# Macaron layer (FFN, retention, FFN): scales of the two FFN quantizations taken from the centred rows, rstd applied to the FFN's sum

**Profiler page.** One profiled execution on the slowest core, in us unless ns is written; L12 is line 12 of the kernel. 1 busy time (PEld: TensorE's weight loads), 2 busy tenths in 40 slices (PEclk: granted clock), 3 DMA queues, 4 the chain that ended last, 5 costly groups with the idle time before them and its releaser, 6 DMA issues.

```text
span 481.1 us, 8190 instructions; the slowest of 8 cores (475.1 to 481.1 us)
## 1 busy us (share of the span) xinstructions
PE 432.2 (90%) x2410; PEld 215.1 (45%) x2456; DVE 343.1 (71%) x657; ACT 190.1 (40%) x270; POOL 256.0 (53%) x328
## 2 busy tenths in 40 slices
PE   0226799999999899999999999999999999999997
PEld 0113354545544435454544545454545455454443
DVE  3886866477888859688686858585947476745784
ACT  1547265236441081607062433516242443614310
POOL 0888765325567654564647455646362534426243
PEclk9999899999999999999999999999999999999999
DMA  7999999954353393535453533645161424244234
GB/s 213 314 182 175 186 163 187 159 101 85 93 110 65 98 199 89 129 60 134 77 141 65 151 71 88 89 88 83 34 96 31 89 45 87 49 62 67 88 110 175
DMA packets 99595, 54.47 MB, mean 113 GB/s; under 512 B 88800, under 2 KB 89056, under 8 KB 99552
## 3 DMA queue, kind: packets, MB, share of 16 engines
q1 hardware_dynamic: 94128, 43.43, 40.1%
q0 software_dynamic: 5280, 10.49, 14.5%
q10 hardware_dynamic: 144, 0.03, 0.0%
HBM read 34.28 MB, written 8.39 MB: 89 GB/s over the span
## 4 chain that ended last, share of the span: by engine, by line
PE 57%; DVE 19%; issue 9%; ACT 5%; DMA 4%; POOL 3%; DVEq 1%; SPq 1%; POOLq 0%; ACTq 0%
PE p L837 49%; DVE arena L445 3%; DMA arena<-arena 3%; DVE arena L533 2%; ACT arena L700 2%; DVE arena L455 2%; DVE p L430 2%; PE p L958 2%; DVE arena L460 1%; PE pstate L938 1%; DMA arena<-wf 1%; PE p L866 1%; POOL arena L1127 1%; DVE arena L485 1%; ACT arena L728 1%
## 5 line engine op out<-in xcount | busy, mean ns | idle before, releaser
L837 PE MATMUL p<-arena 128*128 128x512 bf16 x1667 | 373.0, 379 | 6.8 <-DVE arena L495 1.6
L837 PEld LDWEIGHTS p<-arena 128*128 128x128 bf16 x1712 | 165.1, 98 | 200.1 <-issue 9.5
L445 DVE BATCH_NORM_STATS2 arena<-arena 128x6 f32<-128x512 f32 x96 | 66.4, 692 | 9.8 <-DVE arena L447 2.2
L688 ACT ACTIVATE arena<-arena 128x1024 bf16<-128x1024 f32 x16 | 19.9, 1241 | 129.6 <-POOL arena L1115 129.6
L1155 POOL TENSOR_TENSOR arena<-arena 128x1024 bf16<-128x1024 fp8e4 x16 | 34.3, 2142 | 46.8 <-DVE arena L460 46.8
L700 ACT ACTIVATE arena<-p,arena 128x128 bf16<-128x128 f32 x128 | 46.3, 471 | 20.3 <-POOL arena L1128 20.3
L524 DVE TENSOR_TENSOR arena<-p,arena 128x1024 bf16<-128x1024 f32 x16 | 19.6, 1222 | 40.2 <-PE p L837 39.7
L455 DVE TENSOR_REDUCE arena<-arena 128x32 f32<-128x1024 f32 x29 | 35.2, 1215 | 17.7 <-ACT arena L679 9.7
L938 PE MATMUL pstate<-arena 128*128 128x128 bf16 x168 | 15.9, 256 | 34.2 <-POOL arena L1091 27.2
L1148 POOL TENSOR_TENSOR arena<-arena 128x1024 bf16<-128x1024 fp8e4 x16 | 30.5, 1908 | 29.4 <-DVE arena L460 29.4
L460 DVE SCALAR_TENSOR_TENSOR arena<-arena 128x1024 fp8e4<-128x1024 f32 x29 | 37.2, 1284 | 3.4 <-DVE arena L459 0.5
(11 more groups left out here) (57 smaller groups left out, 413.2 us busy)
## 6 DMA issues: line engine op xcount, KB each, us to landing
arena<-x SPq DMA_DIRECT2D x16, 512.0 KB, 4.6
out<-arena SPq DMA_DIRECT2D x15, 512.0 KB, 2.7
arena<-wf SPq DMA_DIRECT2D x8, 512.0 KB, 10.7
arena<-wk POOLq DMA_DIRECT2D x2, 1024.0 KB, 19.3
arena<-wq POOLq DMA_DIRECT2D x2, 1024.0 KB, 29.8
arena<-wg POOLq DMA_DIRECT2D x2, 1024.0 KB, 38.8
arena<-wv POOLq DMA_DIRECT2D x2, 1024.0 KB, 39.9
arena<-wo POOLq DMA_DIRECT2D x2, 1024.0 KB, 32.0
```

The lines of the kernel that those rows point to most:

```text
L445: step(e.bn_stats(bn_ln[:, n, 6 * half:6 * half + 6], x[:, 512 * half:512 * half + 512]))
L837: last = e.matmul(pair[:, half * 512:half * 512 + 512], lhs[:, kc, :], w[:, kc, half * 512:half * 512 + 512], start=(kc == 0), stop=(kc == ...
```

**Timings so far.**

| what | value |
|---|---|
| three timed executions | 480.3, 481.54 and 483.41 us; median 481.54 us |
| span of the profiled execution (core 0, the slowest of 8) | 481.1 us; its own time is not listed apart from the three |
| spans of all cores | 475.1 to 481.1 us; granted TensorE clock 0.993 to 1.000 of full speed |
| TensorE busy | 432.2 us, 90% |
| VectorE busy | 343.1 us, 71% |
| GpSimd busy | 256.0 us, 53% |
| ScalarE busy | 190.1 us, 40% |
| chain that ended last | PE 57%, DVE 19%, issue 9%, ACT 5%, DMA 4%, POOL 3% |
| largest lines of the chain | L837 PE 49%, L445 DVE 3%, L533 DVE 2%, L455 DVE 2%, L460 DVE 1% |

**Reference program.**

```python
def _layernorm(x, axis=-1, eps=1e-5):
    m = jnp.mean(x, axis=axis, keepdims=True)
    v = jnp.var(x, axis=axis, keepdims=True)
    return (x - m) / jnp.sqrt(v + eps)
...
def _mx_quantize(t, eps=1e-30):            # blocks of 32, FP6 E2M3 grid, largest value 7.5
    rows, K = t.shape
    blocks = t.reshape(rows, K // BLOCK_SIZE, BLOCK_SIZE)
    scales = jnp.maximum(jnp.max(jnp.abs(blocks), axis=-1) / FP6_E2M3_MAX, eps)
    q = _nearest_on_grid(blocks / scales[..., None], _GRID)
    return (q, scales)
...
xq, xs = _mx_quantize(x2)
wq, ws = _mx_quantize(w2)
xd = (xq * xs[..., None]).reshape(x2.shape)
wd = (wq * ws[..., None]).reshape(w2.shape)
out = xd @ wd.T + bias
...
x = L0_attn_X
x = x + 0.5 * _L0_ffn_ref(_layernorm(x, axis=-1), L0_ffn_weight, L0_ffn_bias)
x = x + _L0_attn_ref(_layernorm(x, axis=-1), L0_attn_Wq, L0_attn_Wk, L0_attn_Wv, L0_attn_W_G, L0_attn_W_O)
x = x + 0.5 * _L0_ffn_ref(_layernorm(x, axis=-1), L0_ffn_weight, L0_ffn_bias)
```

**Modification.** VectorE's two steps of the quantization that read a per-row factor of GpSimd (7.5 scaled, times rstd; and minus rstd) now read constants, so codes and scales describe the centred row before division by its deviation. GpSimd makes rstd alone, in two steps and without the two factors. The addition of the FFN's sum to the row becomes one instruction that multiplies the sum by rstd per row and adds the row. It waits in addition for rstd's semaphore. The column of `sm` that holds the temporary of rstd moves.

```diff
--- before.py
+++ after.py
@@ -451,13 +451,12 @@
             e.wait_ge(sem["ld_x%d" % (c % XR)], 16 * (c // XR + 1))
             stats(0, c, "v_st1")
 
-        def quant(n, c, xc, amax, scl, rs, y8, small, done):
+        def quant(xc, amax, scl, rs, y8, done):
             step(e.tensor_reduce(amax.unsqueeze(2), b32(xc), AX, ALU.max,
                                  apply_absolute_value=True))
-            e.wait_ge(sem[small], c + 1)
-            step(e.tensor_scalar(scl, amax, sm[:, n, c, 1:2], FLOOR, ALU.mult, ALU.max))
+            step(e.tensor_scalar(scl, amax, R7_5, FLOOR, ALU.mult, ALU.max))
             step(e.reciprocal(rs, scl))
-            e.scalar_tensor_tensor(b32(y8), b32(xc), sm[:, n, c, 2:3], bc32(rs),
+            e.scalar_tensor_tensor(b32(y8), b32(xc), -1.0, bc32(rs),
                                    ALU.mult, ALU.mult, saturate=False
                                    ).then_inc(sem[done], 1)
 
@@ -467,23 +466,23 @@
             if c >= 2:
                 e.wait_ge(sem["g_xd1"], c - 1)
             if c < 3:
-                quant(0, c, xc1_sb[p], x_amax[c], q1_scl[p], x_rs[c], y81_sb[p],
-                      "g_sm1", "v_q1")
+                quant(xc1_sb[p], x_amax[c], q1_scl[p], x_rs[c], y81_sb[p], "v_q1")
             else:
-                quant(0, c, xc1_sb[p], q1_amax[p], q1_scl[p], q1_rs[p], y81_sb[p],
-                      "g_sm1", "v_q1")
+                quant(xc1_sb[p], q1_amax[p], q1_scl[p], q1_rs[p], y81_sb[p], "v_q1")
 
         def q2(c):
             e.wait_ge(sem["s_xc2"], c + 1)
             if c >= 1:
                 e.wait_ge(sem["g_xd2"], c)
-            quant(2, c, xc2_sb, q2_amax, q2_scl, q2_rs, y82_sb, "g_sm3", "v_q2")
+            quant(xc2_sb, q2_amax, q2_scl, q2_rs, y82_sb, "v_q2")
 
         def ev1(c):
             e.wait_ge(sem["t_f1"], c + 1)
+            e.wait_ge(sem["g_sm1"], c + 1)
             e.wait_ge(sem["g_b1"], c + 1)
-            e.tensor_tensor(x_sb[c % XR], pair_of("f1", c)[:], x_sb[c % XR], ALU.add
-                            ).then_inc(sem["v_ev1"], 1)
+            e.scalar_tensor_tensor(x_sb[c % XR], pair_of("f1", c)[:], sm[:, 0, c, 0:1],
+                                   x_sb[c % XR], ALU.mult, ALU.add
+                                   ).then_inc(sem["v_ev1"], 1)
 
         def st2(c):
             e.wait_ge(sem["v_ev1"], c + 1)
@@ -501,9 +500,11 @@
 
         def ev2(c):
             e.wait_ge(sem["t_f2"], c + 1)
+            e.wait_ge(sem["g_sm3"], c + 1)
             e.wait_ge(sem["g_b2"], c + 1)
-            e.tensor_tensor(x_sb[c % XR], pair_of("f2", c)[:], x_sb[c % XR], ALU.add
-                            ).then_inc(sem["v_ev2"], 1)
+            e.scalar_tensor_tensor(x_sb[c % XR], pair_of("f2", c)[:], sm[:, 2, c, 0:1],
+                                   x_sb[c % XR], ALU.mult, ALU.add
+                                   ).then_inc(sem["v_ev2"], 1)
 
         def mask(c):
             if c == 0:
@@ -645,13 +646,14 @@
         ev2(13)
         ev2(14)
 
+        e.wait_ge(sem["g_sm3"], NC)
         e.wait_ge(sem["g_b2"], NC)
         for half in range(2):
             hs = slice(512 * half, 512 * half + 512)
             e.wait_ge(sem["t_last"], half + 1)
-            e.tensor_tensor(x_sb[(NC - 1) % XR][:, hs], pair_of("f2", NC - 1)[:, hs],
-                            x_sb[(NC - 1) % XR][:, hs], ALU.add
-                            ).then_inc(sem["v_last"], 1)
+            e.scalar_tensor_tensor(x_sb[(NC - 1) % XR][:, hs], pair_of("f2", NC - 1)[:, hs],
+                                   sm[:, 2, NC - 1, 0:1], x_sb[(NC - 1) % XR][:, hs],
+                                   ALU.mult, ALU.add).then_inc(sem["v_last"], 1)
 
 
     def prog_scalar(e):
@@ -686,7 +688,7 @@
             elif c >= 1:
                 e.wait_ge(sem["t_tb"], TURN_NO["t%d" % (c - 1)] + 1)
             e.activation(t_sb, x_sb[c % XR], AF.Identity, scale=sm[:, 1, c, 0:1],
-                         bias=sm[:, 1, c, 1:2]).then_inc(sem["s_t"], 1)
+                         bias=sm[:, 1, c, 2:3]).then_inc(sem["s_t"], 1)
 
         def scopy(c):
             e.wait_ge(sem["t_upd"], c + 1)
@@ -1092,27 +1094,21 @@
                             ALU.mult).then_inc(sem["g_wd"], 1)
 
         def rstd(n, c):
-            step(e.tensor_scalar(sm[:, n, c, 3:4], mv[:, n, c, 1:2], EPS_LN, None, ALU.add))
-            step(e.tensor_tensor(sm[:, n, c, 0:1], sm[:, n, c, 3:4], nhalf[:, 0:1], ALU.pow))
-
-        def smq(n, c, done):
-            rstd(n, c)
-            step(e.tensor_scalar(sm[:, n, c, 1:2], sm[:, n, c, 0:1], R7_5, None, ALU.mult))
-            e.tensor_scalar(sm[:, n, c, 2:3], sm[:, n, c, 0:1], -1.0, None, ALU.mult
-                            ).then_inc(sem[done], 1)
+            step(e.tensor_scalar(sm[:, n, c, 1:2], mv[:, n, c, 1:2], EPS_LN, None, ALU.add))
+            return e.tensor_tensor(sm[:, n, c, 0:1], sm[:, n, c, 1:2], nhalf[:, 0:1], ALU.pow)
 
         def sm1(c):
             e.wait_ge(sem["v_st1"], c + 1)
-            smq(0, c, "g_sm1")
+            rstd(0, c).then_inc(sem["g_sm1"], 1)
 
         def sm3(c):
             e.wait_ge(sem["v_st3"], c + 1)
-            smq(2, c, "g_sm3")
+            rstd(2, c).then_inc(sem["g_sm3"], 1)
 
         def sm2(c):
             e.wait_ge(sem["v_st2"], c + 1)
-            rstd(1, c)
-            e.tensor_scalar(sm[:, 1, c, 1:2], mv[:, 1, c, 0:1], sm[:, 1, c, 0:1], -1.0,
+            step(rstd(1, c))
+            e.tensor_scalar(sm[:, 1, c, 2:3], mv[:, 1, c, 0:1], sm[:, 1, c, 0:1], -1.0,
                             ALU.mult, ALU.mult).then_inc(sem["g_sm2"], 1)
 
         def smG(c):
```

**Outcome.** Change in run time: +0.42%.

The change made the kernel slower: the median is 483.91 us against 481.84 us before (20 executions each), a ratio of 1.0042 with a 95% interval of 1.0033 to 1.0052, or 2 us. The profiled execution has a span of 482.0 us (before 481.1 us).

What follows compares the result with a forecast made beforehand. TensorE bounds the middle, VectorE only around 111 to 184 us and the last stages; of 1.3 to 8 us net VectorE saving a third arrives, 0.5 to 2.5 us, taken as 1 us: 481.5 to 480.5 us, range 477.5 to 483 us.

Steps and rivals of the forecast that it cites:

- a third of the saved VectorE time: About a third of the quantizations lie where VectorE is on the chain, so 0.5 to 2.5 us arrives, taken as 1 us.
- its time isn't what the chain consists of: GpSimd loses two small steps per chunk, but its time was held not to make up the chain; no gain counted.
- the code step: VectorE's code step in each of 32 quantizations: 1284 ns, its like with a constant 1221 ns, so 60 ns less.
- the scale step: VectorE's scale step: 401 ns with a per-row factor, 192 ns with constants on the weights; 50 to 200 ns less taken.
- the addition: VectorE's addition of the sum: from 1222 ns to up to 1284 ns with a per-row factor, 0 to 70 ns more.
- The wait for GpSimd's factors: The scale step's wait for GpSimd, 1.2 us in all, was expected to go.
- where the forecast looked for it: VectorE time counts only where the chain runs through VectorE: around 111 to 184 us and in the last stages.
- the net: Savings less the longer addition: 40 to 260 ns per quantization, 1.3 to 8 us of VectorE's busy time.
- The way to a slower kernel that the prediction named: Additions reading PSUM some 150 ns longer on each of 32, holding TensorE's PSUM pairs: 487 us; slower by over 1%: 0.05.
- The new wait for rstd: The addition's new wait is for a value made several stages earlier and should cost nothing.
- TensorE's long stretch: Between 184 and 335 us TensorE sets the pace, busy 150.16 of 151 us; VectorE time saved there is worth nothing.
- The end: The end itself can gain nothing, since its last two additions get slightly longer.

**Why the prediction was wrong.**

The prediction was 480.5 us, a gain of 1 us from the kernel's 481.5 us; the kernel became 2 us slower, which lies outside the range of 477.5 to 483 us.

**The main cause** is a collision of two instructions that the change does not touch. VectorE's quantization is about 0.25 us shorter from the start of the block maxima to the end of the codes (3.30 against 3.55 us): about half of that is shorter steps, and the rest the wait for GpSimd's factor that is gone. GpSimd's multiplication of codes by scales starts when the codes are done. Near the end of the kernel, in chunks 12 to 14 of its 16 chunks of rows, it now starts 0.21 us ahead of VectorE's gate product (normed retention output times silu gate), where it used to start 0.06 us behind. The one that starts second is held until the first is done, so the product takes 2.25 instead of 0.69 us. In chunks 12 and 13 the product is on the chain of waits that ends last: its result goes through a transpose to the output projection, which TensorE waits for, and its waits for transposes rose from 1.9 to 3.5 us on the slowest core. With GpSimd's multiplication held back until the product is done, in those three chunks and nothing else altered, the changed kernel took 481.25 us, as much as the kernel before (481.26 us on that chip). So the hold took away 0.35 of the 0.42% that the change cost, while the same hold in the kernel before gave nothing clear of noise (ratio 0.9993). With the change made only for the three quantizations concerned and their additions, the kernel took 484.21 us, 0.67% more than before. With the quantization changed everywhere and the additions left alone, it was still slower than before, by 0.23%.

**The step that failed** is the one that took a third of the saved VectorE time as gain, 0.5 to 2.5 us, and held GpSimd to be of no concern since "its time isn't what the chain consists of". In chunks 12 and 13 GpSimd's multiplication is indeed not on the chain. Its start is what mattered: a shorter VectorE step is also an earlier release of GpSimd. The trace before showed the danger. In these chunks the multiplication took 2.40 us, where the same instruction took 1.91 us in the first FFN, and it started 0.06 us behind VectorE's product: a near miss that could be read before the change.

Near the end it happened only where the product is released by a third engine. In chunks 3 to 11 the product follows VectorE's code step directly, so product and multiplication moved together (0.29 us apart before and after). In chunks 12 to 14 the product waits for ScalarE's norm and stayed where it was, and the multiplication alone moved.

**The sizes** were about right. For the code step I took 60 ns and it gained 58 ns (1284 to 1226). For the scale step I took 50 to 200 ns, and its mean gained 83 ns (401 to 318). For the addition I took 0 to 70 ns and it lost 60 ns (1222 to 1282). The wait for GpSimd's factors, 1.2 us, went. A gain did arrive: with the quantization changed alone, the time from the product of chunk 0 to that of chunk 11 was 1.67 us shorter, about a third of the 5.3 us of steps and waiting that the change saves VectorE. Of it 1.07 us came ahead of chunk 3, where the forecast looked for it, and 0.60 us in the part from chunk 3 to chunk 11, most of which it held to be worth nothing.

**What the longer additions cost was too low.** In the net they entered as a subtraction of up to 2.2 us of VectorE's busy time, of which a third would arrive. With the additions changed alone, the kernel took 482.94 us, 0.46% (0.29 to 0.63%) more than before, about as much as their whole added busy time of 31 times 60 ns, or 1.9 us. Only 0.56 us of it can be placed, in the first three chunks. So the changed kernel had no gain left to set against the collision: it is level with the kernel before at chunk 11 (+0.16 and -0.07 us). A second collision seems to have a large share in that. The product of chunk 2 takes 2.29 us in the changed kernel, 0.68 us before, and 0.69 us with the quantization alone. The time from it to the product of chunk 3 is 33.1 us in the changed kernel and 32.1 us before, but 31.7 us with the quantization alone and 32.3 us with the additions alone. In every kernel in which GpSimd still makes the two factors, its multiplication starts 0.72 us behind this product; in the changed kernel, without them, it starts about 0.2 us ahead. No run took this collision away, so its price is not shown.

**What did not happen.** The way to a slower kernel that the prediction named, additions 150 ns longer each, is not what the chip did: they are 60 ns longer. The new wait for rstd costs nothing that the view of waits shows: no addition waits for rstd in it. TensorE's long stretch kept its pace, as forecast: busy 150.16 of 151 us between 184 and 335 us before and after. The end, for which the forecast saw no gain, is 0.2 to 0.3 us shorter behind the last product (26.6 and 26.7 us in two executions, 26.9 us before).

**What stays open.** The parts don't add up: 0.46% for the additions and 0.23% for the quantization are more than the 0.42% of both, and the three chunks alone cost 0.67%. Start order decides each collision, so one part may shift whether the other collides; chunk 2 looks like such a case. Where the rest of the additions' cost arises, at least 1.1 us, was not found. Nor was it found why the two rounds behind the products of chunks 12 and 13 grew by 1.4 and 0.5 us, when both products grew by 1.56 us.

**What to carry to other kernels.**

Before shortening a step, ask whom it releases, and what that engine then runs beside: here a quantization on VectorE that was 0.25 us shorter let GpSimd go first and lengthened by 1.56 us a VectorE instruction that the chain needed. Look in the trace before for pairs of a VectorE instruction with two SBUF inputs and a GpSimd instruction that start within some tenths of a microsecond, and for a duration above its usual one (2.40 against 1.91 us): it tells who loses now, and who may lose after. Then ask what releases each of the two. If both follow the shortened step, they move together and the order stays, as in chunks 3 to 11; if a third engine releases one of them, the order can turn, as in chunks 12 to 14. Where the order matters, fix it with a semaphore instead of leaving it to timing; the wait that did so here cost nothing measurable in the kernel before (0.9993) and gave back nearly the whole loss in the changed one (1.0042 to 1.0007).

**What the runs showed of the hardware.**

- The loser of such a collision waits to the end of the other, whichever engine it is. The held product ended 0.55 us behind the multiplication, and a product by itself takes 0.69 us. GpSimd's multiplication took 2.40 us behind the product and 1.91 us ahead of it; the product 0.69 us ahead and 2.25 us behind. The GpSimd instruction that follows is lengthened too: the bias took 2.80 us beside a held product and 2.34 us otherwise.
- A per-row factor in place of a constant costs VectorE about 60 ns per instruction here, at both widths that the kernel has: 1284 against 1226 ns on 1024 columns, 0.24 against 0.18 us on 32 columns in undisturbed cases.
- Adding a per-row multiplication to a plain addition of a PSUM and an SBUF tile costs the same 60 ns (1222 to 1282 ns on 1024 columns).
